# A five-layer block on eight cores: feed-forward network in halves, silu by tanh, clip behind the transposes, keys normalised elsewhere

**Profile.** One profiled execution on the slowest core, in us unless ns is written; L12 is line 12 of the kernel. 1 busy time (PEld: TensorE's weight loads), 2 busy tenths in 40 slices (PEclk: granted clock), 3 DMA queues, 4 the chain that ended last, 5 costly groups with the idle time before them and its releaser, 6 DMA issues.

```text
span 327.5 us, 5958 instructions; the slowest of 8 cores (318.4 to 327.5 us)
## 1 busy us (share of the span) xinstructions
PE 304.3 (93%) x2420; PEld 240.9 (74%) x2420; DVE 188.9 (58%) x330; ACT 181.6 (55%) x280; POOL 89.7 (27%) x111
## 2 busy tenths in 40 slices
PE   7599999999999999999998999798799999798886
PEld 3387678888999999999997977466567788574362
DVE  1678988796758768454653426787834353104261
ACT  2477679887633342433424458667758888550141
POOL 2068899887810000000000010024560300002000
PEclk9789999999999999999999999999799999789999
DMA  5968009952400300000000630033999979940000
GB/s 71 330 252 269 2 13 285 308 213 34 151 1 2 64 2 0 2 0 19 16 2 0 210 64 0 10 138 78 211 226 220 216 193 262 217 93 0 0 2 6
DMA packets 23893, 34.26 MB, mean 105 GB/s; under 512 B 7285, under 2 KB 18874, under 8 KB 22970
## 3 DMA queue, kind: packets, MB, share of 16 engines
q1 hardware_dynamic: 23866, 33.88, 39.4%
HBM read 26.50 MB, written 0.03 MB: 81 GB/s over the span
## 4 chain that ended last, share of the span: by engine, by line
PE 81%; DVE 9%; DMA 3%; ACT 3%; issue 2%; POOL 1%; SPq 1%; POOLq 0%; DVEq 0%; ACTq 0%
PE ps L1664 17%; PE ps L1939 6%; PE ps L1959 5%; PE ps L1633 5%; PE ps L1634 5%; PE ps L1635 5%; PE ps L1613 4%; PE ps L1611 4%; PE ps L1612 4%; DMA wk<-in_L_xattn_Wk 3%; PE ps L1547 2%; PE ps L1591 2%; PE ps L2103 1%; PE ps L1696 1%; PE ps L1575 1%
## 5 line engine op out<-in xcount | busy, mean ns | idle before, releaser
L824 ACT ACTIVATE p_sb<-s_sb,shift 128x1024 f32<-128x1024 f32 x32 | 36.8, 1151 | 57.2 <-DVE s_sb L1105 57.2
L1664 PEld LDWEIGHTS ps<-ctx_nat,p_sb 128*128 128x128 f32 x512 | 61.8, 191 | 4.1 <-ACT p_sb L824 1.7
L1664 PE MATMUL ps<-ctx_nat,p_sb 128*128 128x129 f32 x512 | 62.6, 275 | 1.1 <-ACT p_sb L824 1.1
L1105 DVE TENSOR_TENSOR s_sb<-ps,k_stats 128x1024 f32<-128x1024 f32 x32 | 39.2, 1224 | 36.1 <-PE ps L1613 32.4
L1116 DVE TENSOR_REDUCE k_stats<-sq 128x4 f32<-128x512 f32 x64 | 43.2, 685 | 6.3 <-ACT sq L812 5.3
L666 POOL TENSOR_TENSOR k_stats<-k_stats,neg_half 128x16 f32<-128x16 f32 x16 | 46.4, 2902 | 1.3
L812 ACT ACTIVATE sq<-ps 128x512 f32<-128x512 f32 x64 | 38.2, 599 | 9.8 <-PE ps L1635 4.7
L969 ACT ACTIVATE xb_p<-ps,xb_shift 128x1024 f32<-128x1024 f32 x32 | 34.2, 1117 | 9.4 <-PE ps L1959 4.6
L1633 PE MATMUL ps<-wk_hi,ctxT_hi 128*128 128x512 f32 x64 | 28.9, 452 | 4.7 <-DVE wk_lo L1084 4.7
L1611 PE MATMUL ps<-q_hi,ctxT_hi 128*128 128x512 f32 x64 | 27.9, 435 | 0.0
L1635 PE MATMUL ps<-wk_hi,ctxT_lo 128*128 128x512 f32 x64 | 26.0, 406 | 0.0
(11 more groups left out here) (393 smaller groups left out, 515.1 us busy)
## 6 DMA issues: line engine op xcount, KB each, us to landing
xb_kT<-xb_khi SPq DMA_DIRECT2D x16, 256.0 KB, 5.5
mo_gate<-in_L_ffn_gate_proj SPq DMA_DIRECT2D x4, 896.0 KB, 15.0
mo_up<-in_L_ffn_up_proj SPq DMA_DIRECT2D x4, 896.0 KB, 12.8
mo_down<-in_L_ffn_down_proj SPq DMA_DIRECT2D x4, 896.0 KB, 19.8
wq<-in_L_xattn_Wq SPq DMA_DIRECT2D x2, 1024.0 KB, 12.7
wo<-in_L_xattn_Wo SPq DMA_DIRECT2D x1, 2048.0 KB, 20.2
w<-in_L_ffn_w SPq DMA_DIRECT2D x2, 1024.0 KB, 10.0
xb_kT<-xb_klo SPq DMA_DIRECT2D x8, 256.0 KB, 5.8
```

The source lines that it names most:

```text
L1105: dve.tensor_tensor(s_sb[:, i % 2, :, :].rearrange("p c (h s) -> p c h s", h=G), ps[:, score_bank(i):score_bank(i) + 2, :].rearrange("p c ...
L1664: last = pe.matmul(at, p_sb[:, i % 2, t, h * S:(h + 1) * S], ctx_nat[:, c, 0:C + 1], start=first and h % 2 == 0, stop=(c2 == NC // 2 - 1 a ...
```

**Timings so far.**

| what | value |
|---|---|
| median of 3 timed runs | 326.06 us (325.89 to 333.42) |
| the profiled execution's own time | 329.26 us |
| span of its slowest core (core 1) | 327.5 us |
| spans of the other cores | 318.4 to 325.4 us |
| mean granted clock, core 1 and the others | 0.974, and 0.985 to 0.995 |
| busy in that span: PE, DVE, ACT, POOL | 93%, 58%, 55%, 27% |
| 211 to 231 us (feed-forward layer, core 1): PE, DVE, ACT busy of 20 us | 14.8, 16.8, 14.8 us |
| DMA share, 231 to 282 us | 0.94 to 0.99 |

**Task.**

```python
def bitlinear158(x, w, b):
    xq = act_quant(rms_norm(x))      # clip(round(x * scale), -128, 127) / scale, scale = 127 / max|x| of a row
    wq = weight_quant(w)
    return jnp.einsum('bsd,od->bso', xq, wq) + b
# third layer, d = 256, inner = 1024
h = silu(bitlinear158(x, w1, b1))
h = gelu(h, approximate=False)
h = layer_norm(h, ln_g, ln_b)
return bitlinear158(h, w2, b2)
# fourth layer, 16 heads of 16, 2032 + 16 context rows
q = _ln((x @ Wq + bq).reshape(b, s1, H, HD), qn_w, qn_b)
k = _ln(kv[..., :HD], kn_w, kn_b)    # of y_main @ Wk + bk
ctx = _attn(qT, k, v)                # and a second attention over the last 16 rows
```

**Modification.** The feed-forward layer's 1024 inner columns go in two halves through product, bias, activation, layernorm and quantisation. Silu becomes `h * (1 + tanh(h / 2))`, with tanh on ScalarE, the product on VectorE and the factor 0.5 inside the gelu. The clip to -128..127 moves into the copies behind the transposes, which VectorE now does in place of ScalarE. The reciprocals of the keys are spread by columns on ScalarE (`k_columns`); keys 0, 1, 2 and 3 are normalised at other points of VectorE's stream, and 4 to 7 behind the next layernorm. The copies of the first stack come in two parts with a count of their own each, and the order of TensorE's and SyncE's work changes with it.

```diff
 # SyncE
                 sp.wait_ge(M["xb_k_high"], (t + 1) * TBLOCKS)
-                for j, n in ((0, 0), (2, 1), (0, 1), (2, 0), (0, 2), (2, 3), (0, 3), (2, 2)):
...
-                    quadrant(j, xb_khi[t], n)
-                sp.wait_ge(M["xb_k_low"], (t + 1) * TBLOCKS)
-                for n in (2, 0, 3, 1):
-                    quadrant(1, xb_klo[t], n)
+                if t == 0:
+                    sp.wait_ge(M["ff_normed"], 2)
+                for first in (0, 2):
+                    for j, n in ((0, 0), (2, 1), (0, 1), (2, 0)):
+                        quadrant(j, xb_khi[t], first + n)
+                    sp.wait_ge(M["xb_k_low"], (t + 1) * TBLOCKS)
+                    for n in (0, 1):
+                        quadrant(1, xb_klo[t], first + n)
+                    if t == 0:
+                        loaded = M["xb_kT1_loaded"]
...
-            sp.wait_ge(M["xb_kT0_loaded"], 12 * 16)
+            sp.wait_ge(M["sb_w_psum"], 5)
+            expert_weights(mo_up, "L1_ffn_up_proj", 3)
+            sp.wait_ge(M["xb_kT0_loaded"], 6 * 16)
+            sp.wait_ge(M["xb_kT1_loaded"], 6 * 16)
             sp.wait_ge(M["xb_q_psum"], 1)
             stack_keys(1, M["xb_kT1_loaded"])
-            sp.wait_ge(M["sb_w_psum"], 5)
-            expert_weights(mo_up, "L1_ffn_up_proj", 3)
 # GpSimd
+            pool.tensor_tensor(x_sb[:, 0, :], x_sb[:, 0, :], b2_all[:, :], ALU.add).then_inc(M["ff_r_done"], 1)
...
+            pool.wait_ge(M["ff_qT_done"], 3)
+            k_low(2)
             ln_rstd(3)
+            k_low(3)
+            pool.wait_ge(M["xb_qk_low"], 1)
+            for b in range(TBLOCKS, KBLOCKS):
                 k_low(b)
 # ScalarE
+            def k_columns(t):
+                act.wait_ge(M["xb_k_rstd"], 2 * t + 1)
+                for g in range(TBLOCKS):
+                    act.activation(xb_rk[:, g, :], xb_dev[:, :], ACT.Copy, scale=quad_mask[:, g:g + 1]).then_inc(M["xb_rk_done"], 1)
...
+                act.activation(xb_rk_hi[:, :, :], xb_rk[:, :, :], ACT.Copy).then_inc(M["xb_rk_done"], 1)
...
-            act.activation(xb_den[:, 0:1], eps2[:, 0:1], ACT.Silu)
...
-            values(0)
-            values(1)
-                act.activation(ff_h2[:, b, :], ff_h[:, b, :], ACT.Silu).then_inc(M["ff_silu"], 1)
-                act.activation(ff_h[:, b, :], ff_h2[:, b, :], ACT.Gelu).then_inc(M["ff_gelu"], 1)
+            act.activation(xb_den[:, 0:1], eps2[:, 0:1], ACT.Gelu)
             k_high(1)
+            for t, r in enumerate(halves):
+                act.activation(ff_sq[:, 0, r], ff_h[:, 0, r], ACT.Tanh, scale=0.5).then_inc(M["ff_silu"], 1)
+            for t, r in enumerate(halves):
+                act.activation(ff_h[:, 0, r], ff_h2[:, 0, r], ACT.Gelu, scale=0.5).then_inc(M["ff_gelu"], 1)
+            for u in range(4):
+                values(u)
+            for t, r in enumerate(halves):
+                act.activation(ff_sq[:, 0, r], ff_h2[:, 0, r], ACT.Square, accum_out=ff_ss[:, t, :]).then_inc(M["ff_ss_done"], 1)
+            k_columns(1)
             k_high(2)
+            for u in range(4, VBLOCKS):
+                values(u)
             k_high(3)
             single_head_copy(0)
             single_head_copy(1)
             single_head_copy(2)
+            act.activation(xb_den[:, 0:1], eps2[:, 0:1], ACT.Sqrt)
+            xnT_copy(2)
 # VectorE
+            quantise(0, xn, ff_q1, [slice(0, D)], lambda: k_normalise(1))
+            scale_back(0)
+            clipped(1, ff_qT1[:, :, :], ps[:, 2, 0:KC * S].rearrange("p (k s) -> p k s", k=KC))
+            k_reciprocals(1)
...
+            quantise(1, ff_h2, ff_h, halves, lambda: k_normalise(2))
+            for g in range(2):
+                clipped(2 + g, ff_qT2[:, 4 * g:4 * g + 4, :], ps[:, 4 + g, :].rearrange("p (i s) -> p i s", s=S))
+            scale_back(1)
+            k_normalise(3)
+            dve.wait_ge(M["y_psum"], 3)
...
+            layernorm(3, 3, meanwhile=lambda: k_reciprocals_low(1))
+            for b in range(TBLOCKS, KBLOCKS):
+                k_normalise(b)
...
+            for b in range(LATE_HIGH, KBLOCKS):
+                dve.tensor_copy(quarter(xb_khi[b // 4][:, :], b % 4), quarter(xb_k[b // 4][:, :], b % 4)).then_inc(M["xb_k_high"], 1)
 # TensorE
+            for u in range(2, VBLOCKS):
+                v_block(u)
+                if u == 3:
+                    single_head_transpose(0)
+            pe.wait_ge(M["ff_h_done"], 2)
+            warm_up(5, 4)
             for g in range(2):
+                pe.wait_ge(M["ff_q_done"], 2 + g)
                 for t in range(4):
                     last = pe.transpose(...)
...
+            single_head_transpose(1)
+            single_head_transpose(2)
+            k_spread(4)
+            k_spread(5)
+            pe.wait_ge(M["xb_k_norm"], 3)
+            xn_transposes(3)
```

More of the change, by code:

```diff
@@ L189, in build @@
         ff_rstd = sb("ff_rstd", [P, B])
+        HALF = FI // 2
         DCA = 16
@@ L400, in build @@
             "wqT_loaded": "DMA: the first, then the second ternary weights transposed",
-            "ff_ss_done": "DVE, then ACT: a sequence's squares summed",
-            "ff_r_done": "Pool: the factor of the layernorm and 1/RMS of its result, then 1/RMS of the second quantisation's rows",
-            "ff_q_done": "DVE: a sequence quantised",
+            "ff_ss_done": "ACT: the squares of a half of the normed inner stream summed",
+            "ff_r_done": "Pool: the factor of the layernorm and 1/RMS of its result, then the stream with the outer bias, then 1/RMS of the second quantisation's rows",
+            "ff_q_done": "DVE: the stream rounded, then a half of the inner stream",
             "ff_qT_psum": "TensorE: a part of it transposed",
[L405 to L409, removed]
+            "ff_qT_done": "DVE: it clipped, in bf16",
+            "ff_h_psum": "TensorE: a half of the inner products",
+            "ff_h_done": "DVE: a half scaled, with its bias, then a half times 1 + tanh, twice its silu",
+            "ff_silu": "ACT: the tanh of half of it",
+            "ff_gelu": "ACT: a half's gelu",
             "ff_lnvar": "DVE: mean and variance of the inner layernorm",
             "ff_lnrstd": "Pool: its 1/deviation",
-            "ff_normed": "DVE: a sequence through the inner layernorm",
+            "ff_normed": "DVE: a half through the inner layernorm",
             "xb_wkv_loaded": "DMA: the second cross attention's weights of k and v, its gains and q's bias, then its weights of q",
             "xb_d_loaded": "DMA: the last rows, their weights, the output's and the biases of k and v everywhere",
-            "xb_kT0_loaded": "DMA: the first eight heads' k in stacked rows",
-            "xb_kT1_loaded": "DMA: the other heads' k in stacked rows",
+            "xb_kT0_loaded": "DMA: the first four heads' k in stacked rows",
+            "xb_kT1_loaded": "DMA: the next four heads' k in stacked rows, then the other eight's",
             "xb_w_split": "DVE: the weights of k (centred) and v in high and low parts, then k's bias centred",
@@ L425, in build @@
             "xb_k_dev": "ACT: the deviations of four blocks, the bank is read",
-            "xb_k_rstd": "DVE: their reciprocals, a block's in its own columns, in high and low parts",
+            "xb_k_rstd": "DVE: their reciprocals, then the low part of them with a block's in its own columns",
+            "xb_rk_done": "ACT: a block's reciprocals in its own columns, then the high part of all four",
             "xb_k_spread": "TensorE: four blocks' reciprocals at a quarter of their keys, in all rows of the heads",
             "xb_k_norm": "DVE: those quarters of the blocks times them, the bank is read",
-            "xb_k_high": "ACT: their high part",
+            "xb_k_high": "ACT, for the last three DVE: their high part",
             "xb_k_low": "Pool: their low part, in place of the blocks",
@@ L921, in _ @@
-            k_high(1)
+            k_deviations(1)
+            act.activation(xb_den[:, 0:1], eps2[:, 0:1], ACT.Gelu)
+            k_high(1)
+            halves = [slice(t * HALF, (t + 1) * HALF) for t in range(2)]
+            for t, r in enumerate(halves):
+                act.wait_ge(M["ff_h_done"], t + 1)
+                act.activation(ff_sq[:, 0, r], ff_h[:, 0, r], ACT.Tanh, scale=0.5).then_inc(M["ff_silu"], 1)
+            for t, r in enumerate(halves):
+                act.wait_ge(M["ff_h_done"], 2 + t + 1)
+                act.activation(ff_h[:, 0, r], ff_h2[:, 0, r], ACT.Gelu, scale=0.5).then_inc(M["ff_gelu"], 1)
@@ L940, in _ @@
             single_head_copy(2)
-            for b in (5, 6, 7):
-                k_high(b)
             act.activation(xb_den[:, 0:1], eps2[:, 0:1], ACT.Sqrt)
             xnT_copy(2)
+            act.wait_ge(M["xb_k_spread"], KBLOCKS)
+            for b in range(TBLOCKS, LATE_HIGH):
+                k_high(b)
             act.wait_ge(M["xb_q_psum"], 1)
@@ L1285, in _, with quantise @@
             dve.wait_ge(M["xn_ready"], 3 * B)
```

(124 more changed lines are left out.)

119 lines of the change are left out of this document (47 added, 72 removed).

**Outcome.** The kernel now needs 5.0% more time.

| | before | changed |
|---|---|---|
| median of 4 runs each | 328.79 us (325.89 to 333.42) | 342.36 us (341.24 to 343.75) |
| ratio, 95% interval | | 1.0505 (1.0429 to 1.0581): slower |
| the profiled execution's own time | 329.26 us | 343.09 us |
| span of its slowest core | 327.5 us (core 1) | 341.4 us (core 2) |
| median span of the 8 cores | 322.2 us | 334.85 us |

A forecast was written before the change was run, and what follows sets the result against it. It took the layer from 211 to 237 us as latency-bound, then unit 32 as waiting for the second key stack (234.2 + 16.6 + 19 = 269.8 us), 2.6 us later: 326.1 + 2.6, rounded to 328.5 us, range 321 to 334 us.

The forecast's parts named there:

- The layer gains 3.3 us at its statistics and about as much at the residual update.: Feed-forward layer: layernorm statistics from 223.74 to about 220.4 us, residual update from 237.25 to about 234 us.
- The scores begin 2.5 us sooner.: Scores behind the query: 2.5 us of the gain is left, so unit 32 would be reached at 264.7, not 267.16 us.
- The first stack starts at 44.0 us, since block 3 is normalised behind the second clip.: First key copies: they wait for block 3's high part, so they start at about 234.2 instead of 225.94 us.
- The queue needs 16.6 us to the second stack's start.: Copy queue, first to second stack's start: 17.7 us before, less a 1.1 us wait, gives 16.6 us.
- The second stack needs 19 us, less than before, as the expert weights go ahead of it.: Second key stack, start to arrival: 20.7 us before, less 1 to 2 us for 0.9 MB of weights ahead.
- Unit 32 waits some 5 us and the rest is unchanged.: Scores: keys arrive at 269.8 us, unit 32 waits some 5 us and starts about 2.6 us later; what follows is unchanged.
- A fall of TensorE's clock in that wait: At unit 32's wait for the keys: a lower TensorE clock could add to the loss; no size given.
- the sum: Whole kernel: 326.1 us plus unit 32's later start of 2.6 us, rounded to 328.5 us.
- the two terms of the copy queue: Key copies: 16.6 us from first to second stack's start, then 19 us to the second stack's arrival.
- its base of 326.1 us: Whole kernel: the time to which the prediction added unit 32's delay of 2.6 us.

**Why the prediction was wrong, and the main cause.**

The main cause of the loss, shown: the copies of the second half of the keys arrive 16.1 us later than before (89.1 against 73.0 us after the residual update behind the first layer, median core), and unit 32 of the fourth layer's scores, the first that needs them, starts 12.9 us later; the last output product of that layer slips by 14.3 us. Letting unit 32 wait for half of these copies only, with nothing else altered, took the kernel from 342.4 to 334.6 us. Holding back the first stack of keys in the kernel before, with nothing else altered, cost it 4.9 us.

TensorE's clock is a second and smaller cause. Filling TensorE's new idle stretches with matmuls whose results nobody reads raised the granted clock of the cores from between 0.945 and 0.974 to between 0.974 and 0.995, and the kernel took 337.3 instead of 342.4 us, while the keys stayed late. With the key work early again no core waited for keys at unit 32, but the kernel took 335.7 us: six cores ran at a granted clock of 0.81 for some 80 us to the end, a level that the changed kernel's profile does not have, and the two cores without it took 321.7 and 329.7 us. With the key work early, TensorE's front filled and GpSimd's low parts behind the query as well, the one execution that a ratio would keep took 326.3 us, level with the kernel before (328.0 us beside it); a single execution proves no ratio.

Point by point, on core 1 and counted from that residual update (190.21 us before, 186.12 us after). Core 1 was the slowest core before and is the fastest after the change, so the median core stands beside it where it tells another story.

- **The layer gains 3.3 us at its statistics and about as much at the residual update.** Forecast 30.2 and 43.8 us, measured 29.9 and 44.1. Right on core 1; in the median core the update gained only 1.5 us (46.9 to 45.4). The tanh and the gelu indeed share one table load; the trace of core 0 has one of 1.28 us at 210.57 us and no other until 234.28 us, with both functions between. The Trainium skill, "ScalarE: Activation LUTs", section "Table sets: the hidden batching unit", lists tanh beside the exp and the sigmoid anchors and counts loads by set; the trace shows that tanh runs in the set loaded for the gelu too.
- **The scores begin 2.5 us sooner.** Wrong: 1.3 us sooner on core 1 and 2.1 us later in the median core, since from the residual update to the rounded query the cores need 10.0 us at the full clock and 12.9 to 13.9 us where it had fallen, against 8.4 us before. It did not count in the end, because unit 32 starts with the keys.
- **The first stack starts at 44.0 us, since block 3 is normalised behind the second clip.** Measured 44.8 us on core 1, 46.2 in the median. The mechanism is right; the median core is 2.2 us later than the forecast.
- **The queue needs 16.6 us to the second stack's start.** The largest miss: measured 251.56 - 230.96 = 20.6 us, 4.0 us more, and 20.2 us in the median core. The forecast took the 17.7 us of before and took off a wait of 1.1 us. That wait went, but the twelve copies took 13.4 us with their gaps instead of 12.8, and the small loads and the expert weights behind them 7.2 instead of 4.9.
- **The second stack needs 19 us, less than before, as the expert weights go ahead of it.** Here the sign was wrong too: measured 273.73 - 251.56 = 22.2 us, against 20.7 before. In the median core it took 22.3 to 22.6 us in the four profiles with 896 KB of weights ahead of it, and 18.0 to 19.2 us in the four with the weights behind it. No run moved the weights alone.
- **Unit 32 waits some 5 us and the rest is unchanged.** The wait was 3.4 to 6.7 us, as forecast, but by luck: the arrival was 8.0 us later than forecast on core 1 (87.6 against 79.6 us), and TensorE was itself ready for unit 32 9.3 us later than forecast. A wait that the forecast put at nothing is one reason: ahead of the product of the last rows TensorE stood 5.2 us on core 1, 2.8 us in the median core, for loads queued behind the late first stack. Behind unit 32 a further 1.4 us went up to the last output product in the median core.
- **"A fall of TensorE's clock in that wait could add to it."** It was named and not priced, and it came earlier than there: TensorE stands 3.68 us behind the first product of the feed-forward layer, and the granted clock of core 0 was 0.78 instead of 1.00 in the stretch of 211 to 221 us; with matmuls in that gap the fall at this place was gone on all cores. On the cores where the lower level lasted into the stretch ahead of the query, it added 3 to 4 us there. The slowest core was one of these, and there the high parts of blocks 5 to 7, moved behind the query, held the second stack back.

So the mechanism and the direction (later by the keys) were right, and the size was a fifth of the measured one: 2.6 us in the sum against 13.6 us. The steps that failed are the two terms of the copy queue, too small by 4.0 us (16.6 against 20.6) and 3.2 us (19 against 22.2) on core 1, with 0.8 us more at the first stack's start; in the median core the arrival is 9.5 us later than forecast. The clock stood outside the sum. Against the forecast time the miss is 13.9 us: 11.0 us of loss that was not foreseen, 2.7 us because its base of 326.1 us lay that far under the median of four, and 0.2 us because 326.1 + 2.6 is 328.7 and was put down as 328.5.

**What to carry to other kernels.**

Work moved into an engine's waits is free only if nothing behind it has a deadline: here the keys had 1.1 to 4.9 us of slack at their far end, through a queue of 24 copies, and their start was moved by 10.5 us. Follow every moved instruction through all its users to the first one that waits, and take the length of a full queue as it will be with what is put in front, not as it was. When a change opens waits in TensorE's stream, price the clock on the stretch that follows, for the slowest of all cores.

**What the runs showed of the hardware.**

- With the key work early, six of eight cores ran at a granted clock of 0.81 from 242 to 245 us to the end, but for some 3.4 us at 0.5 on the way, although TensorE was busy all the time (on core 0 13.00 of 13.00 us from 262 us, 14.99 of 15.00 from 275 us), in the profiled execution; 0.81 lies between the two levels of 0.5 and 1.0. In the kernel before, cores 6 and 7 had 0.81 for their last 12 us. What sets it off was not tried, and so it stays open how much of that kernel's 335.7 us belongs to the change.
- Twelve copies of 256 KB within SBUF took 18.0 to 19.2 us from the first issue to the last arrival (second stack, median core) in the four profiles in which 896 KB of weights were issued behind them, and 22.3 to 22.6 us in the four in which the weights went ahead. Single cores differ as much: 17.8 to 22.0 us in the kernel before alone.
- Pausing TensorE for 3.7 us behind a product was followed by matmuls of a value block at 0.41 us each instead of 0.28 us, until 223.3 us on core 0 and 220.5 us on core 1 of the same kernel.
- The same three casts of 128x512 on VectorE took 1.10 us together with GpSimd idle, 2.20 us in the changed kernel, where GpSimd began to subtract blocks of the same size 0.5 us behind their start (core 3), and 3.15 us in the run in which GpSimd did so beside them from the start; there a 128x256 multiply behind them took 1.18 instead of 0.42 us.
